# One-hots of the edge pass made by four comparisons against one number per partition

## The diff under test

The one comparison of 128x512 that makes the four one-hots of two items, with the row of indices and the target numbers both spread out as streams, becomes four comparisons of 128x128. Each compares the row of indices with one target number for each partition.

```diff
                 if n % 2 == 0:
                     wait(v, summed, n - OR + 2)
-                    vv.tensor_tensor(oh[:, n % OR:n % OR + 2].rearrange("p i h t -> p (i h) t"),
-                                     K.iota[:].unsqueeze(1).to_broadcast([P, 2 * SUP, P]),
-                                     K.rel[:, n * SUP:(n + 2) * SUP].unsqueeze(2).to_broadcast([P, 2 * SUP, P]), ALU.is_equal)
+                    for i in range(2):
+                        for h in range(SUP):
+                            j = (n + i) * SUP + h
+                            vv.tensor_scalar(oh[:, (n + i) % OR, h, :], K.iota[:], K.rel[:, j:j + 1], None, ALU.is_equal)
```

## The computation

```python
s = Wx[v_tgt] @ a_w[h, :d] + Wx[v_src] @ a_w[h, d:] + a_b[h]
s = jax.nn.leaky_relu(s, negative_slope=0.2)
alpha = _segment_softmax(s, v_tgt, n)
outs.append(jax.ops.segment_sum(alpha[:, None] * Wx[v_src], v_tgt, num_segments=n))
```

## Baseline

| what | before |
|---|---|
| time, median of 3 runs | 2387.2 us (2382.2 to 2387.81) |
| span of the profiled execution | 2392.9 us |
| VectorE busy in the whole span | 1416.6 us (59%) |
| stretch 172 to 761 us (the edge pass) | |
| 350 to 450 us of it: TensorE, VectorE, ScalarE, GpSimd busy | 83.77, 85.92, 74.96, 76.72 us of 100 |
| L1067 (scaling), 128x512, x220 | 685 ns each |
| L1083 (adding), 128x522, x220 | 692 ns each |

### Its profile

How to read it: one execution, slowest core, us unless ns; L and a number is a source line. 1 busy time by engine, 2 the same in 40 slices (tenths; PEclk the granted TensorE clock), 3 DMA queues, 4 the chain that set the end, 5 groups by cost and what they waited for, 6 DMA issues and landing times. The chain is left out here.

```text
span 2392.9 us, 35675 instructions
## 1 busy us (share of the span) xinstructions
PE 2009.4 (84%) x8716; PEld 1279.8 (53%) x8716; DVE 1416.6 (59%) x3001; ACT 1020.9 (43%) x3220; POOL 1027.6 (43%) x1051
## 2 busy tenths in 40 slices
PE   5957888888887625259999999897899999999998
PEld 4745666666665313124433444354346888888544
DVE  6646888988888762476666656577852222222343
ACT  2325777777776603465666656344001111111000
POOL 1037777777772404257777777300001111111331
PEclk9978999999999657779999999999999999999999
DMA  5547888888883734777777777785316999999652
GB/s 147 124 151 240 243 246 237 244 239 241 244 235 94 287 107 99 192 249 223 224 224 225 223 223 225 246 283 180 123 53 214 361 368 365 366 366 364 226 191 88
DMA packets 276214, 537.31 MB, mean 225 GB/s; under 512 B 43507, under 2 KB 121947, under 8 KB 275859
## 3 DMA queue, kind: packets, MB, share of 16 engines
q0 software_dynamic: 80544, 261.97, 37.4%
q1 hardware_dynamic: 177043, 240.65, 29.5%
q10 hardware_dynamic: 18464, 32.84, 4.0%
HBM read 449.56 MB, written 86.57 MB: 224 GB/s over the span
## 5 line engine op out<-in xcount | busy, mean ns | idle before, releaser
L852 POOL DMA_INDIRECT g_G<-tab,src_of_item x440 | 445.6, 1013 | 178.6 <-issue 109.1
L917 PE MATMUL g_psA<-g_G,g_oh 128*128 128x261 f32 x1760 | 444.1, 399 | 61.7 <-DVE g_G L1067 48.7
L1222 PE MATMUL g_psA<-g_G,g_oh 128*128 x832 | 387.5, 608 | 76.2 <-SPq L1178 69.0
L1162 POOL DMA_INDIRECT g_G<-tab,src_of_tile x392 | 371.0, 946 | 165.7 <-issue 82.0
L974 ACT ACTIVATE g_G<-g_G 128x64 f32<-128x64 f32 x1760 | 425.1, 336 | 0.0
L1265 DVE TENSOR_TENSOR acc<-acc,g_psA 128x512 f32 x416 | 285.7, 687 | 186.1 <-PE g_psA L1222 145.4
L917 PEld LDWEIGHTS g_psA<-g_G,g_oh 128*128 128x128 f32 x1760 | 327.0, 194 | 125.5 <-DVE g_G L1067 62.4
L1222 PEld LDWEIGHTS g_psA<-g_G,g_oh 128*128 128x128 f32 x832 | 146.4, 190 | 294.4 <-issue 293.1
L2441 PE MATMUL mo_bank<-mo_xT,mo_w 128*128 128x128 f32 x2304 | 269.1, 275 | 0.3 <-ACT mo_xT L2478 0.3
L2344 POOL DMA_INDIRECT mo_g<-tab,mo_slot x72 | 68.1, 946 | 456.9 <-PE mo_bank L2431 325.0
L2441 PEld LDWEIGHTS mo_bank<-mo_xT,mo_w 128*128 128x128 f32 x2304 | 263.0, 192 | 1.0 <-ACT mo_xT L2478 0.5
(11 more groups left out here) (425 smaller groups left out, 2532.4 us busy)
## 6 DMA issues: line engine op xcount, KB each, us to landing
mo_w<-in_L_ffn_w SPq DMA_DIRECT2D x216, 512.0 KB, 8.5
ys<-mo_y ACTq DMA_DIRECT2D x72, 256.0 KB, 5.6
g_ot<-reld SPq DMA_DIRECT2D x27, 512.0 KB, 5.8
ys<-sg_zeros SPq DMA_DIRECT2D x24, 512.0 KB, 4.5
g_G<-tab,src_of_item POOLq DMA_INDIRECT x440
g_pen<-pend SPq DMA_DIRECT2D x216, 32.0 KB
tab<-fi_row SPq DMA_DIRECT2D x25, 261.0 KB, 2.7
xmid<-at_x SPq DMA_DIRECT2D x25, 256.0 KB, 5.1
```

The costliest lines, as they stand in the source:

```text
L852: q.indirect_dma_start(G[:, j % RING, :], None, tab0, bass.IndirectOffsetOnAxis(K.src[:, j:j + 1], 0)).then_inc(gs[g % 3], 16)
L917: ins = tens.matmul(psA[u][:, f, 0:HW], oh[:, n % OR, h, :], G[:, r + h, f * HW:(f + 1) * HW], start=(h == 0), stop=(h == SUP - 1))
L1162: g.indirect_dma_start(G[:, (j + 1) % MR, :], None, table, bass.IndirectOffsetOnAxis(K.src1[:, j:j + 1], 0)).then_inc(got[j % MR], 16)
L1222: tens.matmul(psA[n % MB][:], oh[:, n % MO, :], G[:, ds(tile1 % MR, 1), :].rearrange("p o d -> p (o d)"), start=True, stop=True).then_inc( ...
```

## A guess before measuring

GpSimd's gathers were taken to bound the edge pass. Of 22 us more VectorE work most goes into waiting for gathers; about 3 us stay, 1.4 us of it behind the last gather, giving 2390 us, range 2381 to 2404 us.

## Measured

About level: a run takes 0.31% more time than it did.

The changed kernel takes 2396.86 us (median of 20 executions, 2390.65 to 2404.7), the kernel before 2387.82 us (median of 20, 2382.2 to 2397.08). The ratio is 1.0031, with a 95% interval of 1.0021 to 1.0040, which is 7.4 us (5.0 to 9.6) slower. The ratio is estimated from all executions; the two medians by themselves lie 9.0 us apart. The slowdown lies at the edge of the 0.3% that the forecast named as its likeliest outcome.

The account below looks back on a forecast made before the run.

Parts of the forecast that it names:

- the 0.3% that the forecast named as its likeliest outcome: Whole kernel: time within 0.3% of before, chance 0.52, against 0.13 for faster and 0.35 for slower.
- the forecast had about 3: Edge pass: of 22 us more VectorE work, about 3 us stays visible, behind the last gather and in some groups.
- GpSimd bounds the pass, and VectorE waits for it.: Edge pass: GpSimd's gathers, one each 1.32 us, set the pace; VectorE waits 47.8 us for rows, 23.1 us for TensorE.
- Four comparisons cost 0.20 us more than one, 22 us in all.: VectorE, edge pass: four at 280 ns, 0.08 us of each hidden, cost 0.80 us for two items against 0.60.
- the row used: Profile row for a VectorE operation with a number per partition over 128 columns, 280 ns, taken as one new comparison's price.
- Split or form.: VectorE's comparisons: splitting into four and using a number per partition were priced together, 0.20 us more for two items.
- Most of it goes into the waiting for gathers.: Edge pass: most of the 22 us more VectorE work goes into its 47.8 us of waiting for gathered rows.
- The stretch behind the last gather shows 1.4 us.: End of the edge pass: 7 pairs of items behind the last gather show their extra work, 1.4 us.
- Some groups of items in which VectorE found its rows there add 1.6 us.: Edge pass: groups whose rows were already there show their extra work; with the stretch behind the last gather, about 3 us.
- The gathers take what they took; only if they are disturbed more does it come on the path.: GpSimd's gathers, edge pass: no change counted; more disturbance by the new comparisons adds straight to the path, less gives microseconds back.

## Review

### Why the prediction was right in direction and named less than half of the loss

The main cause: VectorE's four comparisons of 128 columns take 0.80 us from start to start where the one of 512 columns took 0.60 us, 22 us more in the edge pass, but the pass runs at the pace of GpSimd's gathers, and VectorE's waiting takes up most of that. What is left is 7.4 us by the ratio of all executions (9.0 between the medians); the forecast had about 3. The 2396.9 us lie inside the range of 2381 to 2404. The numbers that show both halves: with nearly half of the gathers left out, so that GpSimd no longer set the pace, the same edit cost 20.2 us (2354.2 to 2374.4 us); with all gathers it costs 7.4 us. TensorE's granted clock was 0.93 in the slower of these two passes and 1.00 in the other, but VectorE waited for TensorE only 2.2 us longer.

- *GpSimd bounds the pass, and VectorE waits for it.* Right. In the changed kernel GpSimd never stands still for more than 0.32 us between two gathers. Taking nearly all comparisons away, 64 us of VectorE's work, gained 5.7 us only (2.2 to 9.1).
- *Four comparisons cost 0.20 us more than one, 22 us in all.* Right: 281 ns each at the median against the 280 ns of the row used, and 0.804 against 0.605 us from start to start over the whole pass. The close match has some luck in it. In the 21 places where none of the four lasted over 300 ns they took 0.779 us, and in the 88 where one did 0.810 us, so about 2.7 of the 21.9 us come from comparisons that were held up, which the sum did not have.
- *Split or form.* The forecast priced both as one step. The split alone makes the loss: with the same split in the old form, the target number as a second stream, the kernel took 2399.0 us, 10.5 us above before, in an interval (6.9 to 14.1 us) that overlaps that of the change (5.0 to 9.6 us). There an instruction took 282 ns at the median, against 281 with a number for each partition. The Trainium skill, page "VectorE: DVE Perf Modes", section "The perf-mode tier table", lets float32 operations with one tensor run at twice the rate of those with two, at 2048 columns. The trace shows no such gain for a single comparison of 128 columns, by these two durations.
- *Most of it goes into the waiting for gathers.* Right in kind. That wait fell from 47.8 to 37.5 us, and the one for TensorE's sums from 25.9 to 20.1 us: 16.1 of the 22 us.
- *The stretch behind the last gather shows 1.4 us.* Right: from the start of the last gather to the last addition it took 36.8 us before (36.5 in a second profile) and 38.0 us after, 1.2 to 1.5 us more.
- *Some groups of items in which VectorE found its rows there add 1.6 us.* This term has no counterpart. Where the gathers set the pace, a group done late on VectorE delays only what stands behind the last gather, and that is the term above.
- *The gathers take what they took; only if they are disturbed more does it come on the path.* This is the step that failed: the sum had zero for it. They took 1019 ns in place of 1013, and from the first to the last gather 581.4 us in place of 578.4 (578.4 in both profiles of before). These 3.0 us are the largest part of what the traces show of the loss: 3.0 us in the gathers and 1.2 behind them make the pass 4.2 us longer. The text of the forecast did name such a growth as a danger, without a size.

It is not the new form that disturbs the gathers. With the four comparisons in the old form they took 1024 ns, and with the new ones doubled 1021 ns. With nearly no comparisons they took 995 ns, 7.7 us less in all. Nor is it simply how busy VectorE is: with every second gather left out VectorE was busy for 94 of 100 us (350 to 450 us), against 86 before, and the gathers took 990 ns. What the traces point to is which instruction meets a gather, and when. In the two profiles of before, 90 and 91 of the 440 gathers lasted over 1.08 us, after 96. Of the time above 947 ns, gathers that overlap the comparison of 128x2048 in bf16 (turned_onehots, 28 times in the pass) had 3.5 and 2.3 us before and 6.4 us after, all others 25.8 and 27.2 us before and 25.7 us after. Thus the growth sits at that older instruction. It had 6.1 us too with four comparisons in the old form, and 9.7 us with eight, where 19 gathers that began 0.26 to 0.28 us behind its start all took 0.34 to 0.36 us longer. In the two profiles of before 13 and 17 of the 28 cost the gathers under 0.1 us each, and 2 after. This is read from overlaps; no run took that instruction away.

By the Trainium skill, page "SBUF — State Buffer", section "Who interferes with whom", an instruction of VectorE in a mode that uses both ports and one of GpSimd keep each other out, and the one that issued second waits. The traces agree in that each holds up the other, by the overlaps. At the bf16 comparison it is the gathers that got longer. At the short comparisons of one tensor it is VectorE: 124 of the 440 lasted over 300 ns, each of them beside a gather, while the 28 behind the last gather took 277 ns at the mean, and of the 440 with two tensors only 8 lasted over 300 ns, 346 at most. That the second one waits does not show in the starts of the records: in the changed kernel 18 gathers were 0.10 to 0.16 us longer though the bf16 comparison began 0.14 to 0.21 us behind them. Doubling the short ones of one tensor left the gathers at 1021 ns against 1019.

What stays open: the pass accounts for 4.2 us of 7.4, and the interval of the measured loss begins at 5.0. The traces are one execution for each kernel (two for before), and both of before came from executions slower than its median (spans of 2392.9 and 2395.2 us). Behind the pass nothing systematic is seen: 1625.4 and 1627.8 us before, 1624.6 after.

### What to carry to other kernels

An instruction's price is a fixed part and a part for its columns. Before a wide one is split, take both from rows of the same engine: here 0.60 us at 512 columns and 0.20 at 128 from start to start, so the fixed part is 0.07 us, and the split into four pays it three times more.

Whether such work shows is read from the engine that never waits, not from the busiest one. VectorE was busy for 86 of 100 us and GpSimd for 77, and still GpSimd was the one that never stood still for more than 0.32 us between two instructions. The waiting of the engine behind it is a store that takes up new work until it is used up: here the first 22 us cost 7, the next 87 cost 33.

Ask too what the changed engine does to the one that sets the pace. What its instructions get longer is paid in full; here a growth of 6 ns over 440 gathers was 3 us. And look at the mean beside the median: the median of the gathers moved by 3 ns at most, and the new comparisons had a median of 281 ns and a mean of 306.

### What the runs showed of the hardware

A number for each partition seems to cost VectorE time of its own. In these traces a float32 operation with constants alone on 110x512 (L628) took 422 ns, one with two such numbers on 128x512 (L2113) 540 ns: 118 ns more, so an estimate of 59 ns for each. With one such number, 256 columns (L610) took 347 ns and 128 columns (L677) 280 ns, 0.52 ns a column. With two tensors a column takes twice that, (0.605 - 0.203) / 384 = 1.05 ns from start to start. By these figures 128 columns with a constant would be 422 - 384 x 0.52 = 222 ns, and with a number 281 ns, which is what the new comparison took at the median. The 61 ns that one tensor saves at 128 columns against 283 ns for two are so given back by the number. This is an estimate from few rows; no run tested it by itself.

The rows, grouped by line and shape in the trace of the kernel before:

```profile
L2113 DVE TENSOR_SCALAR sg_xn<-acc,sg_mv 128x512 f32<-128x512 f32 x25 | 13.4, 540 | 1.3 <-PE sg_psN L2070 0.6 <-DMA tab<-sg_xn 0.5
...
L677 DVE TENSOR_SCALAR fi_nr<-fi_df,fi_pb 104x128 f32<-104x128 f32 x4 | 0.9, 280 | 0.0
L628 DVE TENSOR_SCALAR fi_pp<-fi_pp 110x512 f32<-110x512 f32 x2 | 0.8, 422 | 0.0
...
L610 DVE TENSOR_SCALAR fi_relf<-fi_df,fi_nb 110x256 f32<-110x256 f32 x2 | 0.6, 347 | 0.0
```

The issue of a gather on GpSimd, whose work does not depend on VectorE's data, took 995, 1013, 1019 and 1024 ns at the mean in four kernels that differ only in VectorE's comparisons, while its median stayed at 946 to 949 ns. The mean moves by the long ones: 67, 90, 96 and 106 of the 440 lasted over 1.08 us.

Beside GpSimd's gathers VectorE's float32 comparisons with one tensor got longer, and hardly those with two: on 128x128 they took 306 ns at the mean and up to 509 ns, against 283 ns and up to 346 ns. Where no gather ran beside them, 37 comparisons with one tensor took 275 ns at the mean and 281 ns at most.
